# Four layers of an image network on eight cores: the signs and biases of the two convolutions change engines, the maxima contract over 128 rows, and filler products are added

## The chip, the cores and the metric

One Trainium2 chip, eight cores, two dies of four (cores 0 to 3 and 4 to 7). The same program runs on each core, and core c works on image c of a batch of eight; nothing is exchanged between them. The metric is the device time of the slowest core in microseconds (us). The median of three runs of the kernel before is 843.7 us (842.66 to 844.66).

## The reference

The input is (8, 64, 64, 64) in 32-bit floats: 64 channels and 4096 pixels per image. Four layers follow one another.

```
layer 0: xq = quantise(x); q,k,v = 1x1 convolutions to 32 channels; z = softmax(q k^T) v; x = quantise(xq + wp z + bp)
layer 1: q, k (32 channels), v (64) ; x = x + softmax(exp(-|q - k|^2 / 2 sigma^2)) v
layer 2: twice:  s  = sign(x + b_first)                       # +1 or -1
                 c  = conv3x3(s, mean|w| * sign(w)) * 0.25
                 x  = prelu(c + x + b_second, a) + b_third
layer 3: f, g (8 channels), h (64) ; x = gamma * h softmax(f^T g) + x
```

Each attention is 4096 by 4096 for every image.

## The kernel before

The program is written by hand, engine by engine, and a table of **slots** sets the order. `attention_step(slot)` gives the step of attention (a chunk of 128 keys against a block of 1024 queries, 128 steps a layer) that stands in a slot. `TASKS[slot]` holds the other work, laid down by the `lay_out_...` functions. TensorE does a task in its slot, ScalarE and GpSimd one slot later, VectorE two slots later; each engine does its instructions in that order and waits on semaphores. The tensors of an image are held as 128 rows (64 channels of two halves of a block) by 2048; a **block** j of four is 512 columns of it.

The stretches that the change touches are these.

**Maxima of the first block.** Layers 0 and 3 need, ahead of their attention, a bound on the largest score of each query. For block 0 there are 32 "wide maxima", each over 1024 keys: `wide_maximum` (L1159) makes one score tile of 512 keys and one difference tile, ScalarE takes the positive part of the difference (`find_excess`, L844) and VectorE adds it to the first and takes the maximum (L1261, one fused operation). A ring of three pairs of banks joins the three. Layer 0 uses three products over 96 rows (L1177 to L1179), layer 3 two over 64 rows (L1173, L1174; the left operands are `evens`, which lies in `unnorm`, and `negated`, which lies in `zt`). Then GpSimd splits the result (L671, L653, L655), TensorE turns it into rows (L964), and the scores begin (L1055).

**The mix and the two convolutions** (layer 2, in the middle). `mix_channels` (L975) reorders the result of layer 1, VectorE adds x (L1460). For each block, `half_of_signs` (L543) writes the signs of the upper half on VectorE and those of the lower half on GpSimd; ScalarE copies both, one image row lower, to the other 64 rows ("below", L755), so that two taps are contracted in one product. `convolve` (L989) waits for the copies of its own block and of the next. Behind it stand four operations in a row: the sum on VectorE (`after_conv`, L1410), the positive part of its negative on ScalarE (L817), the joining of the two on VectorE (`join`, L1418), and the third bias on ScalarE ("lift", L830), which writes `xm` (in `z0`) or, the second time, `x2`. Only then do the signs of the second convolution, or layer 3, go on from it.

**Tiles of layer 3.** `project_tiles` makes four products to one bank (L938) and two to the banks of `ps_m` (L944), which are single: ScalarE rounds them (L774, L776), VectorE finishes them (`finish_tiles`, L1392, L1395), and only then may the next block's L944 begin.

**Fillers.** `warm(count)` (L920) is a number of products of a tile of zeros (`nothing`) that nothing reads. Before, there are 12 of them at the start and twice 4 in the middle.

## Time and profile before

| what | value |
|---|---|
| median of three runs | 843.7 us |
| the profiled execution | 840.8 us |
| its span on the slowest core (core 1) | 838.2 us |
| spans of the eight cores | 833.8 to 838.2 us (core 2: 837.3) |
| granted clock, mean of the span | 0.948 to 0.960, core 1: 0.950 |
| TensorE busy | 765.9 us, 91% |
| VectorE, ScalarE, GpSimd busy | 60%, 72%, 73% |

The profile is of one execution. Times are counted from the first instruction of the core. A row of the timeline gives start, duration, engine, line, operation, result and operands with their shapes, how many were merged, and in brackets how long the engine had been idle and what ended that. TensorE shows as PE (products) and PEld (loading of the left operand); DVE is VectorE, ACT is ScalarE, POOL is GpSimd. The granted clock is 1.00 when TensorE runs at 2.4 GHz and 0.50 when it runs at 1.2 GHz. The start of products after one another shows the level as well: 512 columns follow each other in 0.21 or in 0.43 us.

### The profile page before, as it was taken

Reading aid. Unit: us, or ns where it says so; the run is one execution under the profiler, and the core shown is the slowest. Engines: PE = TensorE matmul, PEld = TensorE weight load, DVE = VectorE, ACT = ScalarE, POOL = GpSimd, SP = SyncE. Lnnn points to the kernel's source line nnn. Section 1 sums busy time; section 2 is a strip of 40 time slices with the busy share of each in tenths; the row PEclk is TensorE's granted clock in tenths of the full one; section 3 lists DMA queues with packets and bytes.
Section 4 is the critical chain, followed back from the end, with each engine's and each line's share of the span. In section 5 each row is a group of like instructions: output and inputs, shape, how many; then the busy total and the mean of one; then the engine's idle time right before and its main releaser. Section 6 shows DMA issues by size and latency. Waiting matters only on the chain.

```text
span 838.2 us, 13040 instructions; the slowest of 8 cores (833.8 to 838.2 us)
## 1 busy us (share of the span) xinstructions
PE 765.9 (91%) x4864; PEld 221.0 (26%) x4864; DVE 502.4 (60%) x735; ACT 603.3 (72%) x857; POOL 613.3 (73%) x415
## 2 busy tenths in 40 slices
PE   4789999999999899999999999767989989989997
PEld 1232333333333322222221221331222222222222
DVE  6777878768826664069230120357668888778372
ACT  1565666675687789999999999276646756657683
POOL 8606789779769876699799799460039888789595
PEclk9798999999999999999999999999569999999999
DMA  5102853935820000000000000000006818449142
GB/s 137 37 21 67 161 101 101 179 70 135 166 45 7 14 1 21 1 1 0 1 1 1 1 0 1 1 1 1 0 1 143 159 59 164 92 114 172 45 89 48
DMA packets 17630, 49.44 MB, mean 59 GB/s; under 512 B 3104, under 2 KB 5792, under 8 KB 17568
## 3 DMA queue, kind: packets, MB, share of 16 engines
q0 software_dynamic: 11520, 41.95, 24.3%
q1 hardware_dynamic: 6048, 6.67, 2.9%
q8 instruction: 38, 0.62, 0.3%
q14 instruction: 24, 0.20, 0.1%
HBM read 2.86 MB, written 1.05 MB: 5 GB/s over the span
## 4 chain that ended last, share of the span: by engine, by line
PE 65%; ACT 10%; issue 10%; DVE 8%; POOL 6%; DMA 1%; ACTq 0%; SPq 0%; DVEq 0%; POOLq 0%
PE ps_o L1108 21%; PE ps_s L1055 11%; PE ps_o L1084 8%; PE ps_m L1197 6%; POOL sum_p L694 4%; PE ps_s L1197 4%; ACT probs L868 3%; PE ps_d L1121 3%; ACT sim L888 2%; ACT probs L893 1%; PE ps_s L1173 1%; PE ps_s L1174 1%; DVE sim L1261 1%; PE ps_d L1150 1%; PE ps_d L956 1%
## 5 line engine op out<-in xcount | busy, mean ns | idle before, releaser
L694 POOL TENSOR_TENSOR sum_p<-sum_p,probs 128x1024 f32<-128x1024 f32 x171 | 429.0, 2509 | 36.9 <-ACT probs L893 17.6
L893 ACT ACTIVATE probs<-ps_s 128x512 f32<-128x512 f32 x512 | 277.0, 596 | 136.2 <-PE ps_s L1055 130.1
L1108 PE MATMUL ps_o<-probs,values 128*64 128x512 f32 x1024 | 280.0, 626 | 13.2 <-ACT probs L868 9.0
L1266 DVE TENSOR_REDUCE maxes<-ps_m 128x1 f32<-128x512 f32 x252 | 167.7, 685 | 32.4 <-PE ps_m L1197 28.9
L1055 PE MATMUL ps_s<-q,k 128*128 128x512 f16 x512 | 156.7, 387 | 4.2 <-ACT probs L893 2.9
L888 ACT ACTIVATE sim<-ps_s 128x1024 f32<-128x1024 f32 x128 | 130.2, 1093 | 6.9 <-PE ps_s L1055 6.7
L868 ACT ACTIVATE probs<-sim 128x2048 f32<-128x2048 f32 x64 | 126.9, 1982 | 1.6 <-PE ps_o L1108 1.5
L1266 DVE TENSOR_REDUCE maxes<-ps_s 128x1 f32<-128x512 f32 x132 | 90.7, 687 | 25.3 <-PE ps_s L1197 16.1
L1197 PE MATMUL ps_m<-k,q 96*128 96x512 f16 (+1 forms) x252 | 88.2, 399 | 3.3 <-DVE maxes L1266 2.8
L1084 PE MATMUL ps_o<-probs,values 128*32 128x256 f32 x1024 | 82.0, 392 | 0.3 <-ACT unnorm L755 0.3
L603 DVE COPY unnorm<-ps_o 128x512 f32<-128x512 f32 x4 | 2.8, 692 | 127.5 <-PE ps_d L1121 83.5
L1108 PEld LDWEIGHTS ps_o<-probs,values 128*64 128x64 f32 x1024 | 51.6, 136 | 100.8 <-issue 57.3
L714 POOL DMA_DIRECT2D sum_v<-probs x67 | 65.2, 982 | 17.6 <-ACT probs L893 13.0
L1055 PEld LDWEIGHTS ps_s<-q,k 128*128 128x128 f16 x512 | 37.2, 98 | 120.1 <-issue 44.6
L694 POOL TENSOR_TENSOR sum_p<-probs 128x1024 f32<-128x1024 f32 x12 | 29.3, 2443 | 51.6 <-ACT probs L893 35.6
L1515 DVE TENSOR_TENSOR sum_v<-sum_v,probs 128x1024 f32<-128x1024 f32 x26 | 51.0, 1960 | 24.4 <-ACT probs L893 15.9
L671 POOL TENSOR_SCALAR own<-own 128x8 f32<-128x8 f32 x8 | 3.9, 481 | 82.0 <-DVE own L1380 82.0
L1055 PE MATMUL ps_s<-k,q 32*128 32x512 f16 x256 | 51.9, 395 | 1.2 <-ACT probs L893 1.2
L1197 PE MATMUL ps_s<-k,q 96*128 96x512 f16 (+1 forms) x132 | 52.2, 395 | 0.6 <-DVE maxes L1266 0.4
L1197 PEld LDWEIGHTS ps_m<-k,q 96*128 96x128 f16 (+1 forms) x252 | 21.1, 95 | 75.5 <-DVE maxes L1266 65.2
L1261 DVE CUSTOM_DVE_ANT_0 sim<-ps_s,sim 128x512 f32<-128x512 f32 x44 | 30.1, 691 | 12.8 <-ACT sim L844 10.1
L844 ACT ACTIVATE sim<-ps_s 128x512 f32<-128x512 f32 x44 | 26.2, 597 | 13.8 <-PE ps_s L1179 7.6
(211 smaller groups left out, 735.1 us busy)
## 6 DMA issues: line engine op xcount, KB each, us to landing
sum_v<-probs POOLq DMA_DIRECT2D x80, 512.0 KB, 4.7
xin<-in_x SPq DMA_DIRECT2D x4, 256.0 KB, 7.4
out<-x SPq DMA_DIRECT2D x4, 256.0 KB, 3.5
q<-high SPq DMA_DIRECT2D x28, 32.0 KB, 1.9
k<-high SPq DMA_DIRECT2D x28, 32.0 KB, 1.9
x<-in_convn SPq DMA_DIRECT2D x1, 576.0 KB, 9.6
q<-low SPq DMA_DIRECT2D x14, 32.0 KB, 1.9
k<-low SPq DMA_DIRECT2D x14, 32.0 KB, 1.9
```

What stands on the lines that cost most here:

```text
L694: tt(total[:, :], other, probs_of(L, g), ALU.add).then_inc(pool_sum[L], 1)
L714: pool.dma_start(total, probs_of(L, g), accum_op=ALU.add).then_inc(queue_sum[L][chain], 16)
L868: act.activation(probs[:, to:to + 2, :], sim[:, at:at + 2, :], ACT.Exp).then_inc(probs_ready[1], 1)
L888: act.activation(sim[:, g % 4, :], s_tile(g), ACT.Exp).then_inc(sim_ready, 1)
L893: act.activation(probs_of(L, g)[:, bank(t)], landing(score_bank(L, g, t)), ACT.Exp)\
L1055: mm = pe.matmul(ps_s[:, at, :], keys, queries, start=True, stop=True)
L1084: mm = pe.matmul(ps_o[D * a:D * (a + 1), col:col + width], left, right[:, a * width:(a + 1) * width], start=(c == 0 and n == 0), stop=(las ...
L1108: mm = pe.matmul(ps_o[half(t), :], values[L][:, c, :], probs_of(L, g)[:, bank(t)], start=(c == 0), stop=(c == CHUNKS - 1))
L1197: pe.matmul(landing(at), left, right, start=True, stop=True).then_inc(max_ready[L], 1)
L1261: dve.tensor_tensor_reduce(excess(i), landing(pair_banks(i)[0]), excess(i), 1.0, LEAST, ALU.add, ALU.max, maxes[:, at:at + 1]).then_inc(ma ...
L1266: dve.tensor_reduce(maxes[:, at:at + 1], landing(max_bank(L, i)), AX.X, ALU.max).then_inc(max_taken[L], 1)
L1515: tt(total, other, probs_of(L, g), ALU.add).then_inc(vector_sum[L], 1)
```

## The change

Six things are changed together.

1. Both halves of the signs are written by VectorE; `below` waits for one semaphore and stands one slot earlier in the first convolution.
2. GpSimd, which wrote the lower halves, now adds the biases ahead of time: `sim[:, n % 4, HALF:]` becomes x + b_second + b_third while the products run.
3. The sum takes that in place of x. The positive part uses -(sum) + b_third, and the join writes `xm` or `x2` itself; the lift on ScalarE is gone. The join stands one slot later.
4. Wide maxima contract over 128 rows: for layer 0 the fourth 32 rows of the left operands are cleared (on VectorE, at the very start), for layer 3 the first 64 rows of `negated` and `evens` are cleared, on VectorE behind the first tile and on GpSimd.
5. The filler tile holds ones and is called `filler`. Fillers are added: 12 and 12 at the start, 8 ahead of the rows of layer 0's first block, 8 behind each convolution, and 8 in each of the last three `project_tiles`.
6. Two columns of constants change from sums to copies.

```diff
@@ lay_out_start, lay_out_middle
     for j, (slot, bank, at) in enumerate(((2, SPARE, 3), (2, SUMS, 5), (3, SPARE, 6), (4, SUMS, 7))):
+        if j == 2:
+            lay(slot, "warm", 12, 3)
         lay(slot, "qk", 0, j, bank)
...
+    lay(3, "warm", 12, 3)
...
-        lay(m + j + 1, "sign", 0, j)
-        lay(m + j + 2, "below", 0, j)
+        lay(m + j, "sign", 0, j)
+        lay(m + j + 1, "below", 0, j)
...
-            lay(s + 1, "join", i, j)
-            lay(s + 2, "lift", i, j)
+            lay(s + 1, "bend", i, j)
+            lay(s + 2, "join", i, j)
             if i == 0:
-                lay(s + 3, "sign", 1, j)
-                lay(s + 4, "below", 1, j)
+                lay(s + 2, "sign", 1, j)
+                lay(s + 3, "below", 1, j)
+    lay(m + 7, "warm", 8)
+    lay(m + 11, "warm", 8)
@@ GpSimd
-                        half_of_signs(pool, i, j, 1).then_inc(lower_signs[i], 1)
+                        n = i * BLOCKS + j
+                        if n:
+                            pool.wait_ge(based, n)
+                        if i:
+                            pool.wait_ge(conv_taken[0], j + 1)
+                        pool.wait_ge(*((x2_ready, j + 1) if i == 0 else (xm_ready, j + 1)))
+                        ts(sim[:, n % 4, HALF:BLOCK], (x2, xm)[i][:, bank(j)], v((V_B13, V_B23)[i]), 1.0, ALU.add, ALU.mult).then_inc(based, 1)
@@ ScalarE
-                    act.activation((t1, t2)[n % 2][:, :], sim[:, n % 4, 0:HALF], ACT.Relu, bias=v((V_N12, V_N22)[i]), scale=-1.0)\
-                        .then_inc(negative_ready, 1)
+                    act.activation((t1, t2)[n % 2][:, :], sim[:, n % 4, 0:HALF], ACT.Relu, bias=v((V_R13, V_R23)[i]), scale=-1.0)\
+                        .then_inc(bent, 1)
...
-                elif kind == "lift":
-                    i, j = of
-                    n = i * BLOCKS + j
-                    act.wait_ge(joined, n + 1)
-                    act.activation((xm, x2)[i][:, bank(j)], (t1, t2)[n % 2][:, :], ACT.Identity, bias=v((V_B13, V_B23)[i]))\
-                        .then_inc((xm_ready, x_ready[3])[i], 1)
@@ TensorE
                 reader[at] = (tile_ready, 2 * j + 1)
+                if j:
+                    warm(8, j)
                 into(MAX_BANK, MAX_BANK + 1)
...
-                    pe.matmul(landing(first), evens[half(1), queries], tile1[half(1), bank(keys)], start=True, stop=True)
-                    mm = pe.matmul(landing(second), negated[half(1), queries], tile1[half(1), bank(keys)], start=True, stop=True)
+                    pe.matmul(landing(first), evens[:, queries], tile1[:, bank(keys)], start=True, stop=True)
+                    mm = pe.matmul(landing(second), negated[:, queries], tile1[:, bank(keys)], start=True, stop=True)
...
+                    if L == 0 and j == 0:
+                        warm(8, SUMS)
                     pe.wait_ge(own_ready[L], j + 1)
@@ VectorE
+                    dve.memset(negated[0:2 * D, :], 0.0).then_inc(negated_ready[3], 1)
...
-                stt(sim[:, n % 4, 0:HALF], landing(at), v(V_SC1 + i), src[:, bank(j)], ALU.mult, ALU.add)\
+                stt(sim[:, n % 4, 0:HALF], landing(at), v(V_SC1 + i), sim[:, n % 4, HALF:BLOCK], ALU.mult, ALU.add)\
...
-                stt(part, part, v((V_NA1, V_NA2)[i]), sim[:, n % 4, 0:HALF], ALU.mult, ALU.add).then_inc(joined, 1)
+                stt((xm, x2)[i][:, bank(j)], (t1, t2)[n % 2][:, :], v((V_NA1, V_NA2)[i]), sim[:, n % 4, 0:HALF], ALU.mult, ALU.add)\
+                    .then_inc((xm_ready, x_ready[3])[i], 1)
...
-                    half_of_signs(dve, i, j, 0).then_inc(upper_signs[i], 1)
+                    for t in range(2):
+                        ins = half_of_signs(dve, i, j, t)
+                    ins.then_inc(signs_written[i], 1)
```

VectorE, in the first convolution, before, from the sum of block 0 to the signs of block 1 (`padded1` are the signs of the second convolution, L1410 is the sum, L1418 the join):

```order
L1410 SCALAR_TENSOR_TENSOR sim<-ps_s,vec,x2 128x512 [waits conv_ready0]
L543 TENSOR_SCALAR padded0<-x2,vec 64x8x64 [waits x2_ready]
L1418 SCALAR_TENSOR_TENSOR t1<-t1,vec,sim 128x512 [waits negative_ready]
L1410 SCALAR_TENSOR_TENSOR sim<-ps_s,vec,x2 128x512 [waits conv_ready0]
L1418 SCALAR_TENSOR_TENSOR t2<-t2,vec,sim 128x512 [waits negative_ready]
L1410 SCALAR_TENSOR_TENSOR sim<-ps_s,vec,x2 128x512 [waits conv_ready0]
L543 TENSOR_SCALAR padded1<-z0,vec 64x8x64 [waits xm_ready]
L1418 SCALAR_TENSOR_TENSOR t1<-t1,vec,sim 128x512 [waits negative_ready]
```

The same place after the change (L1426 is the sum, L1435 the join, L548 the signs):

```order
L1426 SCALAR_TENSOR_TENSOR sim<-ps_s,vec,sim 128x512 [waits based,conv_ready0] x2
L1435 SCALAR_TENSOR_TENSOR z0<-t1,vec,sim 128x512 [waits bent]
L548 TENSOR_SCALAR padded1<-z0,vec 64x8x64 [waits xm_ready] x2
L1426 SCALAR_TENSOR_TENSOR sim<-ps_s,vec,sim 128x512 [waits based,conv_ready0]
L1435 SCALAR_TENSOR_TENSOR z0<-t2,vec,sim 128x512 [waits bent]
L548 TENSOR_SCALAR padded1<-z0,vec 64x8x64 [waits xm_ready] x2
```

The sum of block 1 now stands ahead of the join of block 0, and the signs of a block stand right behind its join, with nothing of ScalarE between.

TensorE, in the tiles of layer 3, before, from block 1 to block 2:

```order
L938 MATMUL ps_o<-x2,wall 32x512 [waits x_ready_3,unnorm_ready_1]
L938 MATMUL ps_o<-x2,wall 32x512 x3
L944 MATMUL ps_m<-x2,wall 128x512 [waits tile_ready]
L944 MATMUL ps_m<-x2,wall 128x512
L938 MATMUL ps_d<-x2,wall 32x512 [waits x_ready_3,tile_ready]
L938 MATMUL ps_d<-x2,wall 32x512 x3
```

After the change (L944 is now the product that was L938, L952 the one that was L944, L926 a filler):

```order
L944 MATMUL ps_o<-x2,wall 32x512 [waits x_ready_3,unnorm_ready_1]
L944 MATMUL ps_o<-x2,wall 32x512 x3
L926 MATMUL ps_s<-filler 128x512 [waits conv_taken1]
L926 MATMUL ps_s<-filler 128x512 x7
L952 MATMUL ps_m<-x2,wall 128x512 [waits tile_ready]
L952 MATMUL ps_m<-x2,wall 128x512
L944 MATMUL ps_d<-x2,wall 32x512 [waits x_ready_3,tile_ready]
```

Eight fillers stand between the products of a block, ahead of the wait for the single banks.

TensorE at the start of layer 0, after the change, from the values of block 0 to the first maximum; before, the two rows of L926 are not there:

```order
L964 MATMUL ps_m<-wall,xq 128x64 x3
L926 MATMUL ps_s<-filler 128x512 x12
L933 MATMUL ps_d<-xq,wall 64x512 [waits x_ready_0,low_ready_0]
L933 MATMUL ps_d<-xq,wall 64x512
L926 MATMUL ps_s<-filler 128x512 x12
L1186 MATMUL ps_s<-k_0,q_0 128x512 [waits rows_cleared_0,negated_ready_0,placed_0_0]
```

A dozen fillers stands on each side of the projection of block 2.

## Rows read from the trace of the kernel before

**Rows 1.** The page: the chain that ended last, by engine.
```profile
PE 65%; ACT 10%; issue 10%; DVE 8%; POOL 6%; DMA 1%; ACTq 0%; SPq 0%; DVEq 0%; POOLq 0%
```

**Rows 2.** Stretches of core 1: length, busy time (and count) of each engine, granted clock, DMA.
```profile
28.00:33.40 5.40, 5.34 (x13) 1.85 (x14) 2.54 (x6) 1.82 (x4) 4.58 (x14) 0.50 0.17 44
...
587.00:612.00 25.00, 24.89 (x60) 5.99 (x58) 17.78 (x53) 15.93 (x27) 0.00 (x0) 0.50 0.00 0
...
616.00:624.00 8.00, 7.36 (x25) 2.78 (x26) 5.81 (x10) 3.15 (x6) 4.35 (x2) 0.50 0.01 2
```

**Rows 3.** Timeline of TensorE at the start, core 1.
```profile
22.74 1.16 PE L927 MATMUL ps_d<-xq,wall 64*64 64x512 f32 x4 [1.52 <-POOL xq L632]
...
28.06 0.59 PE L1177 MATMUL ps_s<-k,q 96*128 96x512 f16 x1 [4.16 <-DVE zt L1350]
```

**Rows 4.** The same of core 2.
```profile
9.64 4.23 PE L920 MATMUL ps_m<-nothing 128*128 128x512 f16 x12
...
20.22 1.97 PE L956 MATMUL ps_m<-wall,xq 128*128 128x64 f32 x8
...
25.89 0.61 PE L1177 MATMUL ps_s<-k,q 96*128 96x512 f16 x1
```

**Rows 5.** Timeline of TensorE, core 1: maxima, then first scores, of layer 0.
```profile
47.24 0.39 PE L1177 MATMUL ps_s<-k,q 96*128 96x512 f16 x1 [0.24 <-DVE maxes L1261]
...
49.68 0.38 PE L1177 MATMUL ps_s<-k,q 96*128 96x512 f16 x1 [0.25 <-DVE maxes L1261]
...
65.72 1.03 PE L1055 MATMUL ps_s<-q,k 128*128 128x512 f16 x2 [0.50 <-ACT q L755]
...
71.94 0.60 PE L1055 MATMUL ps_s<-q,k 128*128 128x512 f16 x2
...
73.48 0.60 PE L1055 MATMUL ps_s<-q,k 128*128 128x512 f16 x2
```

**Rows 6.** Signs by shape: count, busy us, mean ns, idle before.
```profile
L543 DVE TENSOR_SCALAR padded<-x,vec 64x512 bf16<-64x512 f32 x4 | 2.2, 541 | 0.1
...
L543 POOL TENSOR_SCALAR padded<-x,vec 64x512 bf16<-64x512 f32 x4 | 8.3, 2080 | 1.9 <-DVE x L1460 1.9
```

**Rows 7.** Timeline of the two convolutions, core 1.
```profile
545.06 1.90 PE L975 MATMUL ps_s<-cst,tab 128*64 128x64 f32 x32
...
547.63 1.51 PE L989 MATMUL ps_s<-padded,conv_w 128*64 128x512 bf16 x12 [0.67 <-ACT padded L755]
...
558.99 4.48 PE L989 MATMUL ps_s<-padded,conv_w 128*64 128x512 bf16 x24 [4.24 <-ACT padded L755]
...
562.89 1.05 ACT L755 ACTIVATE padded<-padded 64x1024 bf16<-64x1024 bf16 x1
562.90 0.75 DVE L1418 SCALAR_TENSOR_TENSOR t<-t,vec,sim 128x512 f32<-128x512 f32 x1 [0.40 <-ACT t L817]
...
563.97 0.72 ACT L830 ACTIVATE x<-t,vec 128x512 f32<-128x512 f32 x1
...
564.09 2.83 PE L989 MATMUL ps_s<-padded,conv_w 128*64 128x512 bf16 x24 [0.62 <-ACT padded L755]
```

**Rows 8.** Timeline of the tiles of layer 3, core 1.
```profile
576.64 1.13 PE L944 MATMUL ps_m<-x,wall 64*128 64x512 f32 x4 [0.66 <-DVE q L1395]
...
580.30 1.13 PE L944 MATMUL ps_m<-x,wall 64*128 64x512 f32 x4 [1.54 <-DVE q L1395]
```

**Rows 9.** Maxima of layer 3, core 1: first and last of 32.
```profile
583.83 0.69 DVE L1261 CUSTOM_DVE_ANT_0 sim<-ps_s,sim 128x512 f32<-128x512 f32 x1
...
612.88 0.69 DVE L1261 CUSTOM_DVE_ANT_0 sim<-ps_s,sim 128x512 f32<-128x512 f32 x1 [0.22 <-ACT sim L844]
```

**Rows 10.** The same of core 7: first and eleventh of 32.
```profile
583.42 0.69 DVE L1261 CUSTOM_DVE_ANT_0 sim<-ps_s,sim 128x512 f32<-128x512 f32 x1
...
591.46 0.69 DVE L1261 CUSTOM_DVE_ANT_0 sim<-ps_s,sim 128x512 f32<-128x512 f32 x1
```

**Rows 11.** A stretch of core 7, as in rows 2.
```profile
587.00:591.50 4.50, 3.68 (x19) 1.69 (x18) 3.37 (x11) 3.27 (x7) 0.00 (x0) 1.00 0.01 2
```

More of the change, by code:

```diff
@@ L357, in program @@
         ident = sb("ident", [P, P], F16)
-        nothing = sb("nothing", [P, HALF], F16)
+        filler = sb("filler", [P, HALF], F16)
         high = sb("high", [P, 2, HALF], F16)
@@ L516, in program @@
         x2_ready = sem("x2_ready")
-        upper_signs = [sem(f"upper_signs{i}") for i in range(2)]
-        lower_signs = [sem(f"lower_signs{i}") for i in range(2)]
+        signs_written = [sem(f"signs_written{i}") for i in range(2)]
         sign_ready = [sem(f"sign_ready{i}") for i in range(2)]
@@ L606, in _ @@
         def _(pool):
-            starts = [(nothing[:, :], 0.0), (ones[:, :], 1.0)]
+            starts = [(filler[:, :], 1.0), (ones[:, :], 1.0)]
             starts += [(parts[:, :, :], 0.0) for parts in (own_parts[0], own_parts[1], own_parts[3], key_parts)]
@@ L732, in _ @@
                     pool.wait_ge(z_ready[1], BLOCKS)
-                    pool.memset(evens[PARTS:P, :], 0.0).then_inc(negated_ready[3], 1)
+                    pool.memset(evens[PARTS:P, :], 0.0).then_inc(rows_cleared[3], 1)
+                    pool.wait_ge(rows_cleared[3], 1)
+                    pool.memset(evens[0:2 * D, :], 0.0).then_inc(rows_cleared[3], 1)
+                    pool.wait_ge(rows_cleared[3], 2)
                 if slot in OWN:
@@ L807, in task @@
                     act.activation(pixel_kq[:, t, :, :], pixel_kq[:, t, :, :], ACT.Square).then_inc(squared, 1)
-                elif kind == "join":
+                elif kind == "bend":
                     i, j = of
@@ L914, in into, with warm @@
                     pe.wait_ge(*value)
-            def warm(count):
-                into(MAX_BANK + 1)
+            def warm(count, at=MAX_BANK + 1):
+                into(at)
                 for _ in range(count):
-                    pe.matmul(landing(MAX_BANK + 1), nothing[:, 0:P], nothing[:, :], start=True, stop=True)
+                    pe.matmul(landing(at), filler[:, 0:P], filler[:, :], start=True, stop=True)
             def project(L, j, at):
@@ L1169, in wide_maximum @@
                 if i == 0:
[L1170 removed]
+                    pe.wait_ge(negated_ready[L], {0: 1, 3: 4}[L])
+                    pe.wait_ge(rows_cleared[L], 2)
                 queries = slice(qc * P, (qc + 1) * P)
                 if L == 3:
[L1173 to L1174 removed]
+                    pe.matmul(landing(first), evens[:, queries], tile1[:, bank(keys)], start=True, stop=True)
+                    mm = pe.matmul(landing(second), negated[:, queries], tile1[:, bank(keys)], start=True, stop=True)
                 else:
[L1176 removed]
+                    own, nearer, farther = q[L][:, queries], k[L][:, pixels(keys, 0)], k[L][:, pixels(keys, 1)]
                     pe.matmul(landing(second), own, farther, start=True, stop=False)
                     pe.matmul(landing(first), own, nearer, start=True, stop=True)
[L1179 removed]
+                    mm = pe.matmul(landing(second), negated[:, queries], nearer, start=False, stop=True)
                 mm.then_inc(max_ready[L], 1)
@@ L1282, in prepare @@
             def prepare():
+                dve.memset(q[0][PARTS:P, 0:BLOCK], 0.0).then_inc(rows_cleared[0], 1)
+                dve.memset(negated[PARTS:P, :], 0.0).then_inc(rows_cleared[0], 1)
                 dve.wait_ge(vec_loaded, 16)
@@ L1290, in prepare @@
                 tt(extremes[:, 0, :], extremes[:, 0, :], extremes[:, 1, :], ALU.max).then_inc(extremes_ready, 1)
-                for col, of in ((V_N11, V_B11), (V_N21, V_B21), (V_N12, V_B12), (V_N22, V_B22)):
+                for col, of in ((V_N11, V_B11), (V_N21, V_B21)):
                     ts(v(col), v(of), -1.0, None, ALU.mult)
@@ L1295, in prepare @@
                     ts(v(col), v(of), -1.0, 1.0, ALU.mult, ALU.add)
+                for col, of in ((V_R13, V_B13), (V_R23, V_B23)):
+                    dve.tensor_copy(v(col), v(of))
                 for col, of in ((V_B13, V_B12), (V_B23, V_B22)):
@@ L1415, in join @@
                 n = i * BLOCKS + j
-                dve.wait_ge(negative_ready, n + 1)
-                part = (t1, t2)[n % 2][:, :]
-                stt(part, part, v((V_NA1, V_NA2)[i]), sim[:, n % 4, 0:HALF], ALU.mult, ALU.add).then_inc(joined, 1)
+                dve.wait_ge(bent, n + 1)
+                if i:
+                    dve.wait_ge(based, BLOCKS)
+                stt((xm, x2)[i][:, bank(j)], (t1, t2)[n % 2][:, :], v((V_NA1, V_NA2)[i]), sim[:, n % 4, 0:HALF], ALU.mult, ALU.add)\
+                    .then_inc((xm_ready, x_ready[3])[i], 1)
             def prepare_convolution(i):
```

17 lines of the change are left out of this document (7 added, 10 removed).

## The prediction

> **What bounds the kernel now.** I read the page first. The chain that ended last is 65% TensorE [rows 1], so time is saved where TensorE's work gets shorter or is waited for less. Then the granted clock: its mean is 0.950 on core 1, and (1 - 0.950) / 0.5 of 838.2 us is 84 us at the lower level. The stretches show where: 28 to 33 us (maxima of layer 0), 587 to 612 (maxima of layer 3), 616 to 624 (first steps of layer 3) are wholly at 0.50 [rows 2], that is 1.2 GHz, though TensorE is busy for nearly all of each. Last the timeline of the three places that the change touches: the start, the convolutions, the tiles and maxima of layer 3. The steady attention of the three layers (some 700 us) isn't touched, so what these places gain or lose moves the end by as much.
>
> **Maxima of layer 3.** The rows tell two kinds of maxima apart. Triples over 96 rows at 1.2 GHz filled TensorE (5.34 of 5.40 us), and after them the clock rose: at 47 us it runs at 0.38 us a product [rows 2, 5]. Pairs over 64 rows filled it as well (24.89 of 25.00 us) and the clock stayed at 0.50 for all of it [rows 2]. Busy time was the same, so what differs is the kind of product, and rows in use is the one difference I can name. I take it that pairs over 128 rows behave at least as the triples over 96 did. The cleared rows are zeros; but the first dozen fillers of before were all zeros and took 4.23 us on core 2 [rows 4], where twelve at 0.43 would take 5.1, so the clock rose during products of zeros.
> What the level is worth: the 32 maxima took 29.05 us from first to last at the low level (core 1) [rows 9]. Core 7 was at 1.00 until 591.5 [rows 11] and did ten intervals, with the projection of values among them, in 8.04 us [rows 10]. I take 0.8 of that for the projection, which leaves 0.72 for one, just above the 0.69 that VectorE needs for it. 8.04 + 21 x 0.72 = 23.2. So **-5.9 us**. Bounds: 0 (clock stays low) and -5.9. The contraction costs nothing in time itself: the products over 96 rows at full clock last 0.38 to 0.39 us [rows 5] and follow at 0.21, and nothing shows rows adding to it.
> The Trainium skill (TensorE: Matmul & The Clock Gate, Part 1, What's actually happening) says that the gate is set by how busy the engine has been recently. This trace doesn't bear that out taken alone: the 25 us of rows 2 were full and stayed at 1.2 GHz. By that rule the added rows change nothing, and this term is 0; it is the second rival below.
>
> **The convolutions.** Before, the signs of a block wait for GpSimd, 2.08 us each, against 0.54 on VectorE [rows 6]. Products wait for the copy of the next block's signs, so GpSimd's four in a row pace the first convolution, and TensorE then idles 4.24 us before the second [rows 7]. Now the walk with durations of rows 6 and 7 (sum or join 0.67 of the 0.75 in the row and sign 0.42, the rest taken to lie under the next operation, positive part 0.72, copy 1.05, twelve products 1.5 alone and 1.33 in a row, 0.05 for a handover). Mixing ends at 546.96, so the first products start at 547.0 instead of 547.63; the copies are ready at 545.5, 547.1 and, for block 3 (x2 at 547.7, two signs, copy), 549.7. Products of the four blocks end at 548.5, 549.8, 551.3, 552.6. VectorE: sums 0 and 1 until 550.6, join 0 (the positive part waits behind the four copies on ScalarE, until 550.4) 551.3, signs 552.2, sum 552.9, join 1 553.6, signs 554.5, sum 555.2, join 2 555.9, signs 556.8, join 3 557.5, signs 558.4; copies end at 553.3, 555.6, 557.9, 559.5. VectorE is now what paces it. The second convolution starts at 555.7 and its blocks end at 557.2, 559.4, 561.1, 562.4, where before the last ended at 564.09 + 2.83 = 566.9: **-4.5 us**. The eight fillers ahead of it (1.73 at full clock) stand in the idle time from 552.6 to 555.7 and cost nothing; at 1.2 GHz they take 3.4 and end 0.3 late.
> The eight behind it aren't covered: x2 of block 0 is ready at 561.0 and the tiles could start at 562.4: **+1.7 us**.
> The biases on GpSimd are 128 x 512 32-bit operations that the rows don't show; between one sign (2.08) and nothing, they are off the path unless the join's signs on VectorE are slowed by them. Rows 6 bound that: 0.54 against the 0.42 that I used, for 16 signs some 8 of which are on the path: **+0.7** (bounds 0 and 8 x 0.54 = 4.3, each sign doubled).
> The Trainium skill (SBUF — State Buffer, Who interferes with whom) says that VectorE and GpSimd share a pair of ports by an exclusive lock, and that the later one blocks fully. No row here has a sign blocked for a whole GpSimd operation: with GpSimd at work on signs all through, VectorE's mean is 0.54 [rows 6]. By the rule the sum would move toward the upper bound just given.
>
> **Tiles of layer 3.** One round of the single banks is 3.66 us (580.30 - 576.64) at full clock [rows 8]. In one round TensorE now has four small products (1.0), eight fillers (1.7) and its own 1.13: 3.8, so 0.2 more than the round for two blocks. VectorE gets a memset (I take 0.4, no row) and the last join (0.67) between tile 0 and tile 1; that costs some +0.4. Against it: from the first L944 to the first maximum the trace of before has 583.83 less 566.9, 16.9 us, for what is 4 rounds and some 1 us (15.6) at full clock, so -1.3 or more comes back if the fillers keep the clock up here. In sum +0.2 x 2 + 0.4 - 1.5 = **-0.7**. Other end, if they are cold: 2.0 + 3.4 + 2.0 = 7.4 a round, +3.7 each for three.
>
> **The start.** On core 1 the maxima begin at 28.06, after 1.52 and 4.16 us of idle time [rows 3]. Two dozens of fillers at full clock are 5.2: they fit. The reward is that the maxima run at 0.81 (three in 49.68 - 47.24) instead of 1.28 (three products at 0.43) for the 5.4 us of rows 2: 4.2 of them, **-2.0 us**. On core 2 the clock had fallen before, so the values took 1.97 and ended at 22.2, and the maxima began at 25.89 [rows 4]. There the first dozen takes about 4.7 (rows 4 show 4.23 for one in which the clock rises), then projection 1.1 and dozen 2.6: maxima at 30.6, 4.7 late, less some 1.4 for their pace: **+3.3**. The clock's phase differs from core to core and run to run, and the slowest core counts.
> Before the rows of block 0 of layer 0, eight fillers stand in 2 us of idle time. After it the scores at 65.72 and 71.94 are three steps apart, 2.07 each, and the next takes 1.54 [rows 5]: **-1.6 us** if the clock now stays up.
> The first steps of layer 3 at 0.50 (8 us) [rows 2] get no filler ahead of them, and the idle time before them stays: 0.
>
> **Sum.** Core 1: -5.9 - 4.5 + 1.7 + 0.7 - 0.7 - 2.0 - 1.6 = -12.3. A core that begins as core 2 did has +3.3 in place of -2.0: -7.0. Core 1's span of 838.2 becomes 825.9, core 2's of 837.3 becomes 830.3, which is 7.9 below the slowest of before. Which of the two kinds ends last is chance over eight cores; I take about the middle, **-10.2**. The profiled execution was 840.8 us, so 830.6; the median of three was 843.7, 2.9 above it, so the forecast is **833.5 us**.
>
> **Rivals.**
> - *The start costs more than it gives* (838 to 841 at most). If a core holds 1.2 GHz through both dozens, these take 10.2 and the projection 2.0, and its maxima begin at 34.4, 8.5 us late. -10.2 - 2.5 + 8.5 is -4: 839. Against it: the first dozen raised the clock inside itself.
> - *The maxima of layer 3 stay at 1.2 GHz* (rows don't matter, or zeros don't count). Then -10.2 + 5.9 = -4.3: 839.4. For it: the skill's rule, and full pairs that never rose. Against: the full triples.
> - *Fillers at 1.2 GHz stand on the path* (slower). The mechanism is one: eight fillers of 0.43 in each of three rounds of the tiles, +11, and 1.7 more behind the convolution. With the convolutions' -4.5, and the low clock also in the maxima, the sum is about +8: 852. It decides from the point where fewer than one round in three runs at full clock. Against it: a row of fillers is what raised the clock at the start.
> - *More than the forecast*: no core begins like core 2, so that the slowest gains all of core 1's -12.3, and the clock is also kept up in short gaps between the maxima of layer 0, some 2 us that no row here shows: 829.4.
>
> **Numbers.** Forecast 0.66 (829.5 to 837.5), bad start 0.1, low maxima 0.13, slower 0.04, more 0.07. That the change does nothing measurable would need two of these at once. The range, 828.5 to 839.5, takes in most of the rivals on the faster side. A difference of 0.2% (1.7 us) is about what can be told from none: faster by that 0.94, same 0.02, slower 0.04.
>
> **What would show it.** The granted clock at 1.00 in the maxima of layer 3, and first to last in 23 to 24 us; if it is 0.50 there, the reading of rows in use is wrong. GpSimd without any sign, VectorE filled from 550 to 559, the wait of 4.24 us before the second convolution gone, and its last product 4 to 5 us earlier after the mix. A round of the tiles at 3.8. The first maximum of layer 0 not later than before on most cores, and the clock at 1.00 from there; a core where it begins at 30 us or later is the bad start. Steps of layer 3's start still at 0.50. The forecast is wrong if the slowest core's gain in the middle is under 7 us, or if the start costs it more than 3.

## The result and the profile after the change

The changed kernel takes 832.6 us, the median of four runs (831.2 to 833.9); the kernel before took 843.25 beside it (842.7 to 844.7). The ratio is 0.9871, with a 95% interval of 0.9845 to 0.9897: 10.9 us faster (8.7 to 13.1). The forecast was 833.5. The total was met, in part by luck: the convolutions gave less than their term, the start of layer 3 was put at nothing and cost time, and the start of the program gave more than its terms; the three nearly cancelled. Comparisons leave out executions in which one die ran disturbed, so some medians below rest on two or three runs.

Besides the slowest core, the mean over the eight cores is used below, since it doesn't hang on the one core that fared worst. It was 837.7 before (20 runs), and is 827.4 after (4 runs): 10.3 less. The slowest core is 3.4 above the mean after, and was 3.6 above it before.

The page of the kernel after, profiled on core 1 (832.1 us): busy time, granted clock in 40 slices, and the chain that ended last, which answers to [rows 1]:

```profile
PE 766.9 (92%) x4936; PEld 224.8 (27%) x4936; DVE 508.1 (61%) x746; ACT 598.3 (72%) x849; POOL 605.3 (73%) x416
...
PEclk9999999999999999999999999989969999999999
...
PE 63%; issue 11%; ACT 10%; DVE 9%; POOL 7%; DMA 1%; ACTq 0%; DVEq 0%; SPq 0%; POOLq 0%
```

The mean granted clock of core 1 went from 0.950 to 0.977, and the one place where the page still shows it well below full is the start of layer 3 (the 6). Where each stage went, in us, as means over the eight cores of the two profiles:

| stage | before | after | difference |
|---|---|---|---|
| until the first maximum of layer 0 | 26.5 | 27.0 | +0.5 |
| from there to the first score | 38.0 | 34.6 | -3.4 |
| from there to the mix | 473.2 | 470.3 | -2.9 |
| mix to the last product of the convolutions | 27.9 | 26.4 | -1.4 |
| from there to the first maximum of layer 3 | 17.5 | 18.5 | +1.0 |
| the 32 maxima, first to last | 28.8 | 23.0 | -5.8 |
| last maximum to the end | 224.5 | 226.2 | +1.6 |

Stretches of core 1 after, in the columns of [rows 2]. The rows at 28 us and 580 us answer to its first two, the one at 604 to its third:

```profile
28.00:33.40 5.40, 4.74 (x22) 1.73 (x21) 3.92 (x12) 3.59 (x6) 4.62 (x13) 1.00 0.17 44
...
580.00:602.00 22.00, 17.76 (x67) 4.67 (x66) 19.05 (x61) 17.73 (x31) 0.00 (x0) 1.00 0.00 1
604.00:617.50 13.50, 12.47 (x48) 4.21 (x50) 7.35 (x12) 5.05 (x10) 6.47 (x4) 0.50 0.01 1
659.00:661.50 2.50, 2.50 (x10) 0.40 (x8) 1.09 (x3) 0.28 (x1) 2.26 (x1) 0.50 0.93 177
686.00:689.00 3.00, 3.00 (x10) 0.41 (x8) 1.98 (x4) 1.09 (x2) 1.50 (x3) 0.50 0.97 209
740.50:743.50 3.00, 3.00 (x11) 0.59 (x12) 1.70 (x4) 0.90 (x2) 2.08 (x2) 0.50 0.95 216
```

Both kinds of maxima run at 1.00 now, and VectorE (19.05 of 22 us) sets their pace. Behind them core 1 spends 13.5 us at the low level, and falls again three times in the steady attention of layer 3.

**Maxima of layer 3**, core 1, first and last of 32, as in [rows 9]:

```profile
579.44 0.69 DVE L1272 CUSTOM_DVE_ANT_0 sim<-ps_s,sim 128x512 f32<-128x512 f32 x1
...
602.42 0.69 DVE L1272 CUSTOM_DVE_ANT_0 sim<-ps_s,sim 128x512 f32<-128x512 f32 x1
```

22.98 us in place of 29.05, and within 0.02 of that on all eight cores.

**The start and the first scores**, TensorE of core 1, as in [rows 3, 5]:

```profile
19.57 1.41 PE L964 MATMUL ps_m<-wall,xq 128*128 128x64 f32 x8
20.82 2.75 PE L926 MATMUL ps_s<-filler 128*128 128x512 f16 x12
23.50 1.08 PE L933 MATMUL ps_d<-xq,wall 64*64 64x512 f32 x4
24.51 2.76 PE L926 MATMUL ps_s<-filler 128*128 128x512 f16 x12
27.72 0.38 PE L1186 MATMUL ps_s<-k,q 128*128 128x512 f16 x1 [0.45 <-issue]
...
63.26 0.61 PE L1063 MATMUL ps_s<-q,k 128*128 128x512 f16 x2 [0.77 <-ACT q L769]
...
67.23 0.60 PE L1063 MATMUL ps_s<-q,k 128*128 128x512 f16 x2
...
68.78 0.60 PE L1063 MATMUL ps_s<-q,k 128*128 128x512 f16 x2
```

Both dozens ran at full clock (2.75 and 2.76 us) and ended ahead of the first maximum. The step between scores is 1.55 from 67.23 on, where [rows 5] had 2.07.

**The convolutions**, core 2 (whose clock stayed up), against [rows 6, 7]:

```profile
533.38 1.31 DVE L548 TENSOR_SCALAR padded<-x,vec 64x512 bf16<-64x512 f32 x2
533.52 0.90 POOL L762 TENSOR_SCALAR sim<-x,vec 128x512 f32<-128x512 f32 x1 [0.98 <-DVE x L1478]
...
548.90 1.51 PE L997 MATMUL ps_s<-padded,conv_w 128*64 128x512 bf16 x12 [2.10 <-ACT padded L769]
...
551.70 1.51 PE L997 MATMUL ps_s<-padded,conv_w 128*64 128x512 bf16 x12 [1.28 <-ACT padded L769]
...
553.83 2.83 PE L997 MATMUL ps_s<-padded,conv_w 128*64 128x512 bf16 x24 [0.62 <-ACT padded L769]
...
556.60 1.90 PE L926 MATMUL ps_m<-filler 128*128 128x512 f16 x8
...
558.42 1.06 PE L944 MATMUL ps_d<-x,wall 64*32 64x512 f32 x8
559.42 1.13 PE L952 MATMUL ps_m<-x,wall 64*128 64x512 f32 x4
```

A pair of signs takes 1.31 us with GpSimd's bias beside it. The copies come every 2.80 us (548.90 to 551.70), and the second convolution waits for each. Behind it the eight fillers stand on the path.

**The tiles**, core 1, as in [rows 8]: the rounds are 3.89, 4.41 and 3.88 us.

```profile
563.73 1.13 PE L952 MATMUL ps_m<-x,wall 64*128 64x512 f32 x4
...
567.62 1.13 PE L952 MATMUL ps_m<-x,wall 64*128 64x512 f32 x4
...
572.03 1.13 PE L952 MATMUL ps_m<-x,wall 64*128 64x512 f32 x4 [0.46 <-DVE q L1410]
...
575.91 1.13 PE L952 MATMUL ps_m<-x,wall 64*128 64x512 f32 x4
```

### The profile page after: what moved, and what is told of

Its sections match the earlier page's. It is cut to its first block, busy times and chain, and to the rows that moved or that the text cites. A ratio compares the mean times of both kernels' runs of the same rounds, so it can differ in the third digit from the quotient of the medians.

```text
span 832.1 us, 13195 instructions; the slowest of 8 cores (821.7 to 832.1 us)
## 1 busy us (share of the span) xinstructions
PE 766.9 (92%) x4936; PEld 224.8 (27%) x4936; DVE 508.1 (61%) x746; ACT 598.3 (72%) x849; POOL 605.3 (73%) x416
## 4 chain that ended last, share of the span: by engine, by line
PE 63%; issue 11%; ACT 10%; DVE 9%; POOL 7%; DMA 1%; ACTq 0%; DVEq 0%; SPq 0%; POOLq 0%
PE ps_o L1116 21%; PE ps_s L1063 10%; PE ps_o L1092 8%; PE ps_m L1206 6%; POOL sum_p L699 5%; ACT probs L874 4%; PE ps_s L1206 4%; PE ps_d L1129 3%; ACT sim L894 2%; ACT probs L899 1%; DVE sim L1272 1%; ACT sim L850 1%; DVE padded L548 1%; DVE maxes L1277 1%; PE ps_d L964 1%
## 5 line engine op out<-in xcount | busy, mean ns | idle before, releaser
L1277 DVE TENSOR_REDUCE maxes<-ps_m 128x1 f32<-128x512 f32 x252 | 167.5, 685 | 32.8 <-PE ps_m L1206 28.9
L1063 PE MATMUL ps_s<-q,k 128*128 128x512 f16 x512 | 154.9, 383 | 4.5 <-ACT probs L899 2.9
L1277 DVE TENSOR_REDUCE maxes<-ps_s 128x1 f32<-128x512 f32 x132 | 90.7, 687 | 26.2 <-PE ps_s L1206 16.3
L719 POOL DMA_DIRECT2D sum_v<-probs x67 | 67.3, 1013 | 17.6 <-ACT probs L899 11.5
L1063 PEld LDWEIGHTS ps_s<-q,k 128*128 128x128 f16 x512 | 36.9, 97 | 119.2 <-issue 44.0
L1092 PEld LDWEIGHTS ps_o<-probs,values 128*32 128x32 f32 x1024 | 20.3, 108 | 51.9 <-issue 38.1
```

Of the source, the lines that this page charges most:

```text
L719: pool.dma_start(total, probs_of(L, g), accum_op=ALU.add).then_inc(queue_sum[L][chain], 16)
L1063: mm = pe.matmul(ps_s[:, at, :], keys, queries, start=True, stop=True)
L1092: mm = pe.matmul(ps_o[D * a:D * (a + 1), col:col + width], left, right[:, a * width:(a + 1) * width], start=(c == 0 and n == 0), stop=(las ...
L1277: dve.tensor_reduce(maxes[:, at:at + 1], landing(max_bank(L, i)), AX.X, ALU.max).then_inc(max_taken[L], 1)
```

## Experiments

Twelve further kernels stand below the changed one. "Mean core" is the mean of the eight spans over a kernel's runs.

| kernel | median | ratio, 95% interval | mean core |
|---|---|---|---|
| changed | 832.6 | 0.9871 (0.9845 to 0.9897) | 827.4 |
| changed, maxima of layer 3 over 64 rows | 837.5 | 0.9932 (0.9908 to 0.9956) | 832.9 |
| changed, no added fillers | 832.2 | 0.9869 (0.9847 to 0.9891) | 828.1 |
| changed, bias behind its signs | 832.9 | 0.9864 (0.9827 to 0.9901) | 826.9 |
| changed, fillers ahead of layer 3's rows | 830.1 | 0.9847 (0.9823 to 0.9871) | 825.3 |
| changed, no added fillers, maxima of layer 3 over 64 rows | 839.7 | 0.9954 (0.9935 to 0.9973) | 834.6 |
| before, 128 rows alone | 835.3 | 0.9899 (0.9864 to 0.9934) | 831.1 |
| changed, bias and layer 3 fillers | 829.0 | 0.9821 (0.9792 to 0.9851) | 823.3 |
| the same without 8 behind the convolutions | **827.2** | **0.9800 (0.9768 to 0.9831)** | 822.0 |
| that without the tiles' fillers | 827.6 | 0.9815 (0.9781 to 0.9848) | 821.5 |
| that without the 8 between the convolutions | 830.2 | 0.9841 (0.9814 to 0.9869) | 823.3 |
| changed, no dozens at the start | 832.5 | 0.9870 (0.9843 to 0.9898) | 827.5 |
| changed, fillers of zeros | 832.8 | 0.9880 (0.9849 to 0.9911) | 827.5 |

### The rows in use: taken back, and alone

```diff
-                    pe.matmul(landing(first), evens[:, queries], tile1[:, bank(keys)], ...)
+                    pe.matmul(landing(first), evens[half(1), queries], tile1[half(1), bank(keys)], ...)
-                    mm = pe.matmul(landing(second), negated[:, queries], tile1[:, bank(keys)], ...)
+                    mm = pe.matmul(landing(second), negated[half(1), queries], tile1[half(1), bank(keys)], ...)
```

> The changed kernel, but the two products of a wide maximum of layer 3 contract over rows 64 to 127 again. Theory (the products over more rows keep the clock up): the clock falls to 0.50 within the first few maxima of layer 3 and stays there until the scores, the 32 maxima take 27 to 29 us from first to last instead of 22.98, and the median is 4 to 6 us above the changed kernel's 832.6. Rival (the fillers in the tiles ahead of them are what keeps the clock up, the rows do nothing): maxima in 23 us, median 832.6 within 1.5.

The other way round, the 128 rows and their clearing (in layer 0 too) were put into the kernel before, and nothing else:

> The kernel before with the wide maxima over 128 rows alone. Theory: the 32 maxima of layer 3 take 23.0 us from first to last, 6.1 less, with the clock at 1.00, and this is the largest single part of the change: median about 837.5 (843.4 less 6). Rival: the rows raise the clock only together with the fillers ahead of the tiles; then the maxima take over 26 us on some cores, and the median stays above 840.

With everything else of the change in place and 64 rows, the maxima take 28.0 to 28.9 us and the mean core is 5.5 longer. With the rows alone they take 23.33 us on all cores, and the mean core is 6.4 shorter (831.1, where the kernel before had 837.5 beside it); the median, 835.3, rests on two runs. A stretch of each, the taken back first (core 4), then alone (core 1), in the columns of rows 2:

```profile
583.00:610.00 27.00, 24.20 (x66) 5.99 (x65) 19.05 (x56) 15.59 (x27) 0.65 (x3) 0.50 0.00 1
```

```profile
586.00:606.00 20.00, 15.96 (x62) 4.41 (x62) 16.99 (x53) 15.67 (x29) 0.00 (x0) 1.00 0.00 0
```

The 64-row products fill TensorE to 90% and stay at 0.50; the 128-row ones fill it to 80% and stay at 1.00. These two shares aren't alike, since a product takes twice as long at 0.50. The fair pair is the first 4 us of the maxima, where both kinds start at full clock: the taken back kernel (core 4), then the changed one (core 1):

```profile
578.85:582.85 4.00, 3.31 (x12) 0.72 (x12) 3.59 (x12) 3.06 (x6) 0.00 (x0) 1.00 0.01 2
```

```profile
579.45:583.45 4.00, 3.34 (x12) 0.93 (x13) 3.56 (x12) 3.03 (x6) 0.00 (x0) 1.00 0.01 2
```

TensorE was as busy in one as in the other, with no pause above 0.5 and 0.6 us. Over 64 rows the clock fell at 583, over 128 rows it didn't. This holds on every core: in the three profiles with 64-row maxima (24 cores) the clock was low for 18 to 28 us of them, in the eleven with 128-row maxima (88 cores) never. The rule of the Trainium skill (TensorE: Matmul & The Clock Gate, Part 1, What's actually happening) that the gate follows how busy the engine has been would give both kinds one level; the measured levels differ. What counts here as well is how many rows a product uses, also where half the rows of its left operand hold zeros. The rival of low maxima falls.

### The fillers: none, of zeros, and stage by stage

Without any added filler (all that the fifth point of the change adds taken back; the tile holds ones):

> The changed kernel without any of the added fillers (those of before, 12 and twice 4, stay). Theory: maxima of layer 0 begin at the low clock as before, so the first score comes at 63 to 65 us instead of 60 to 63.5; the clock falls at 62 to 65 us again; in the middle the fillers' 1.9 us behind the convolutions is saved but the tiles run partly at 1.2 GHz. Maxima of layer 3 still 23 to 24 us on most cores. Median 3 to 5 us above the changed kernel's 832.6. Rival (fillers stand on the path as much as they help): within 1.5 of it.

The median is the same (832.2 against 832.6), and the mean core 0.7 longer. So the 72 added fillers brought next to nothing in sum, though they moved every stage: without them the first score comes 1.9 us later on the mean, the way from there to the mix is 473.5 us in place of 470.3, the tiles' first product to the single banks comes 27.2 us after the mix in place of 29.2, and the last maximum to the end is 223.3 in place of 226.2. A stretch ahead of the mix at the low level, here on core 5 of this kernel, was there on seven of eight cores before the change, on none after it, and on four here:

```profile
535.00:538.00 3.00, 2.75 (x10) 0.54 (x6) 1.91 (x3) 0.00 (x0) 0.00 (x0) 0.50 0.00 0
```

Ones or zeros:

```diff
-            starts = [(filler[:, :], 1.0), (ones[:, :], 1.0)]
+            starts = [(filler[:, :], 0.0), (ones[:, :], 1.0)]
```

> The changed kernel with the filler tile full of zeros in place of ones; nothing that is read depends on it. Theory: what the fillers hold doesn't matter to the clock, so every stage is as in the changed kernel: first score at 60 to 64 us, 470 us to the mix, 44.45 us to the first maximum on most cores, and a median of 832.6 within 1.5 us. Rival: products of zeros count less; then the clock falls in the stages with fillers, as without them: a first score at 62 to 65, 473.5 us to the mix, and low stretches in the tiles.

Means of 34.4 us from the first maximum to the first score (34.6 with ones), the maxima in 22.98 and 827.5 for the mean core: what the fillers hold makes no difference that these runs can tell.

Without the two dozens at the start, the eight ahead of the rows kept:

```diff
-        if j == 2:
-            lay(slot, "warm", 12, 3)
...
-    lay(3, "warm", 12, 3)
```

> The changed kernel without the two dozens of fillers at the start; the eight ahead of the first rows of layer 0, and all others, stay. The recorded step: the dozens are worth 2.0 us (the first maxima run at full clock), the eight 1.6 us. Then the first score comes some 2 us later than in the changed kernel (60.1 to 63.6 there), at 62 to 65.6, the clock stays up behind it, and the median is near 834.5. Rival: the eight alone keep the clock up from the maxima on; then the first score is later still, but from it to the mix the time is 470 us as in the changed kernel. Other rival: it needs the dozens for the whole of it, and from the first score to the mix the time is 473.5 us, as without all added fillers.

The first score comes at 62.9 on the mean (61.7 with the dozens, 63.6 without any added filler, 64.6 before). So the dozens give 1.3 us there, the eight 0.6, and the last 1.0 came without a filler. From there to the mix it is 470.5: the eight alone keep the clock up behind the first scores, and the stretch ahead of the mix doesn't come back on seven of the eight cores. The start itself was cold, on this kernel's core 3:

```profile
24.50:30.50 6.00, 4.16 (x10) 1.49 (x11) 3.73 (x7) 2.00 (x4) 5.48 (x9) 0.50 0.19 50
```

The expected 834.5 was missed; the median is 832.5. The mean core is unchanged (827.5): what is lost at the start comes back behind the maxima of layer 3, where this kernel spends 224.8 us against 226.2.

### The convolutions: alone, and the bias at another time

The signs, biases and joins without the added fillers and without the 128 rows in layer 3. The maxima of layer 0 still contract over 128 rows here, so what this kernel gains ahead of the mix isn't the convolutions':

> The change to signs, biases and joins alone: no added fillers, the maxima over 64 rows of layer 3 as before. Theory: in the changed kernel the last product of the convolutions ends 26.0 us after the mix begins, against 27.4 to 28.1 before, since a pair of signs on VectorE takes 1.31 us while GpSimd adds its bias. So the convolutions alone are worth 1.4 to 2.1 us here, and the median is about 841.5. Rival (the recorded step): the convolutions are worth 4.5 us, hidden in the changed kernel by the fillers; then the last product ends 23.1 us after the mix begins and the median is near 839.

The last product ends 26.2 to 26.4 us after the mix on seven cores, and never at 23.1. That is the theory's stage; the median (839.7) lies between the two. The mean core is 2.9 shorter than that of the kernel before beside it (837.5); from the mix to the last product it gained 1.4.

In the changed kernel GpSimd may add a block's bias as soon as x is there, at the very time at which VectorE writes that block's signs. Here it waits for the signs instead:

```diff
-                        pool.wait_ge(*((x2_ready, j + 1) if i == 0 else (xm_ready, j + 1)))
+                        pool.wait_ge(signs_written[i], j + 1)
```

> The changed kernel, but GpSimd adds the bias of a block only when both signs of the block are written, so that it doesn't run beside them. Theory (the second sign of each pair is held back by GpSimd's bias, 1.31 us for a pair): a pair takes 0.85 to 0.95 us, from the start of the mix to the last product of the second convolution passes 23 to 24 us instead of 26.0 (core 2), and the median falls by 1.5 to 3. Rival (a sign over the lower half is slow by itself): pairs stay at 1.3 us, median same; or the joins take the collision in place of the signs and nothing is gained.

A pair and its bias, second convolution, core 3 of this kernel:

```profile
544.39 0.98 DVE L548 TENSOR_SCALAR padded<-z,vec 64x512 bf16<-64x512 f32 x2
...
545.56 0.69 POOL L762 TENSOR_SCALAR sim<-z,vec 128x512 f32<-128x512 f32 x1 [2.97 <-DVE padded L548]
```

The pair takes 0.98 in place of 1.31 and the bias 0.69 in place of 0.90. The last product of the convolutions ends 24.16 us after the mix on every core (26.0 at best with the bias beside), and the first maximum comes at 42.6 in place of 44.45. So 1.8 us of the missing gain were the two engines at work at once. By itself this doesn't show in the median (832.9): behind the maxima this kernel spent 228.8 us on the mean, 2.6 more than the changed one, for the reason shown next.

### The steps behind the maxima of layer 3

TensorE waits 2.7 us there for GpSimd's parts of the result, and then runs products over 32 rows. Core 1 after the change:

```profile
604.37 0.62 PE L972 MATMUL ps_m<-ident,own_parts 128*32 128x128 f16 x8 [2.72 <-POOL own_parts L660]
...
605.84 0.60 PE L1206 MATMUL ps_m<-k,q 32*128 32x512 f16 x1 [0.31 <-DVE k L1402]
...
609.55 1.98 PE L1116 MATMUL ps_o<-probs,values 128*64 128x512 f32 x4
```

Twelve fillers were put into that wait:

```diff
-                    if L == 0 and j == 0:
-                        warm(8, SUMS)
+                    if j == 0:
+                        warm(8 if L == 0 else 12, SUMS)
```

> The changed kernel with 12 more fillers ahead of the rows of block 0 of layer 3, where TensorE waits 2.7 us for GpSimd. Theory (the clock falls in this wait and in the products over 32 rows behind it, and costs the slowest core up to 5 us): the first steps of layer 3 run at 1.00 or are low for a shorter time, from the last maximum to the end passes 222 to 224 us on every core instead of 224 to 230, median 3 to 5 lower. Rival (the products over 32 rows bring the clock down whatever stands ahead): low from about 604 as before, only later; median same within 1.5 or up to 0.5 worse for the 12 products.

Core 4 of this kernel, the fillers in their place, and the stretch that is at 0.50 in the changed kernel:

```profile
602.69 2.75 PE L926 MATMUL ps_o<-filler 128*128 128x512 f16 x12 [0.28 <-ACT sim L850]
605.37 0.41 PE L972 MATMUL ps_m<-ident,own_parts 128*32 128x128 f16 x8
...
604.00:617.00 13.00, 11.61 (x68) 4.03 (x67) 9.74 (x17) 6.79 (x13) 7.83 (x7) 1.00 0.00 1
```

On three cores the clock doesn't fall there at all, and on the others the low stretch is 3 to 10 us; the median falls by 2.4 and the mean core by 2.1. The expected 222 to 224 us from the last maximum to the end was reached on three cores only: the mean is 225.2 against 226.2 in the two profiles. Half of the low time just behind the maxima is gone (4.7 us on the mean against 8.9); that of the steady attention isn't. Twelve fillers take 2.75 us, just the wait.

What is left of the differences behind the maxima is in the short low stretches of the steady attention. Each of the 112 cores of the fourteen profiles was read for its time at the low level, in the first 25 us behind the last maximum and from there on. A line through them gives 221.5 us + 0.18 of the early low time + 0.50 of the later one, with a spread of 0.9 us. It is a line through what happened, no experiment. Core 1 after the change has 13.7 and 10.2 us (229.7 us to the end), core 2 has 6.8 and 3.4 (224.9). A microsecond at the low level in the steady part costs a half: TensorE bounds it. Where a core has none of it, as core 4 of the next kernel, which needs 221.8, it looks so:

```profile
607.50:810.00 202.50, 192.65 (x1200) 47.30 (x1202) 149.31 (x204) 137.09 (x254) 172.00 (x107) 1.00 0.53 111
```

### Put together

Both edits, the later bias and the twelve fillers:

> The changed kernel with two edits together: twelve fillers ahead of the own rows of block 0 of layer 3, and GpSimd's bias behind the signs of its block instead of beside them. Theory: the two add, since they act in different stages: from the mix to the first maximum 42.6 us (44.45 without the later bias), and from the last maximum to the end 223.5 to 227.7 (224 to 230 without the fillers); median about 828.3. Rival: the slowest core is set by the short stretches of low clock in the steady attention of layer 3, which fall differently from run to run; then an earlier start is lost on some core and the median stays at 830.

From the mix to the first maximum 42.6 us on every core, 225.5 to the end on the mean, and a mean core of 823.3, 4.1 below the changed kernel. In their stages the two add. In the mean core the single edits had given 0.5 and 2.1, 2.6 together, and the rest is of the size by which the steady attention alone moves a kernel. Then the eight fillers behind the second convolution were left out:

```diff
-    lay(m + 11, "warm", 8)
```

> As the version with both edits, and without the eight fillers behind the second convolution. Theory: these eight stand on the path (1.8 us from the last product of the convolution to the tiles in the changed kernel), so the first maximum comes 1.8 us earlier, 40.8 us after the mix begins; median 1.8 below that version, about 826.5. Rival: without them the clock falls in the tiles, where a stretch at 0.50 cost some 1.6 us in the kernel without added fillers; then there is no gain.

The first maximum comes 40.8 us after the mix on every core, 1.83 earlier, and the clock stays up in the tiles. The median is 827.2, the best of all, 16 us under the kernel before (0.9800). The difference from the changed kernel is 5.4 us. From this version the tiles' fillers were left out:

```diff
-                if j:
-                    warm(8, j)
```

> The best version so far (later bias, twelve fillers ahead of the rows of layer 3, none behind the second convolution) without the eight fillers in each of the last three rounds of the tiles. Theory: these keep the clock up and cost 0.2 a round; without them the clock falls at about 573 us for 6 us, and the first maximum comes 42.5 us or later after the mix begins, against 40.8; median 1 to 2 us above 827.2. Rival: with the earlier convolutions the clock stays up by itself; then the rounds take 3.66 us and the first maximum comes at 40.2.

The low stretch comes on seven cores, and the first maximum at 40.6 (one core), 41.5 (four) or 43.7 (three), 42.2 on the mean. A round and the stretch of core 3:

```profile
565.30 2.08 PE L949 MATMUL ps_m<-x,wall 64*128 64x512 f32 x4 [2.52 <-DVE q L1407]
...
565.00:575.00 10.00, 9.03 (x27) 3.46 (x28) 4.22 (x5) 3.54 (x5) 0.00 (x0) 0.50 0.00 0
```

The stage is 1.4 worse, as the theory had it, but the time isn't: 827.6, and a mean core of 821.5 against 822.0. The steps behind the maxima took 224.1 in place of 225.8. So the fillers of the tiles can't be shown to pay. The ones between the convolutions, left out of the best version:

```diff
-    lay(m + 7, "warm", 8)
```

> The best version so far without the eight fillers ahead of the second convolution too, so that no added filler stands in the convolutions. Theory: these eight fill a wait of TensorE and cost nothing where they stand; without them TensorE idles from the end of the first convolution to the second, some 3.3 us, and the clock falls at about 553 us for 6 us, which ends the convolutions 0.3 to 2 us later; median 0 to 2 us above 827.2. Rival: VectorE sets the pace there, and a low clock costs TensorE only time in which it would wait; then the convolutions end 24.2 us after the mix begins, as before, and only the tiles may start cold.

The clock falls at 547 to 550 us on all eight cores. On the four where it stays low for 6.5 us, as in this row of core 0, the convolutions end at 24.9 to 25.0, and on the other four at 24.17:

```profile
549.00:555.50 6.50, 5.58 (x28) 2.65 (x30) 5.09 (x9) 4.33 (x5) 2.42 (x3) 0.50 0.00 0
```

That is 0.4 us on the mean, and so much these eight are shown to give: they stand in idle time, cost nothing, and keep the clock up. The mean core is 1.3 longer and the median 830.2, but most of that lies behind the maxima (227.0 us to the end against 225.8), and that the eight bring it isn't shown.

## Why the prediction came out as it did

**Maxima of layer 3, -5.9: right.** -5.8 on the mean, -6.1 on core 1, and the reading of rows in use is shown both ways. It is the largest single term.

**Convolutions, -4.5, and signs slowed, +0.7: the step that failed.** Together they were to end the last product 3.8 us earlier; it was 1.9 on six cores (26.0 against a mean of 27.9) and 1.4 on the mean. The mechanism was as told: GpSimd has no signs, the wait of 4.24 us is 2.10, and VectorE sets the pace. The size of a pair of signs was wrong. The walk took 2 x 0.42 = 0.84 us; alone it is 0.98, and with a bias beside it 1.31. The +0.7 priced the second of these from the row of before in which GpSimd wrote signs meanwhile (0.54 each), and took the lower end of its bounds (0 to 4.3); eight times the difference of 0.12 is 1.0 in any case, not 0.7. Eight pairs at 0.33 are 2.6, of which 1.84 lie on the path, as the later bias shows; eight times the 0.14 left are 1.1, and with them 24.16 becomes the 23.1 of the walk. That the whole rest is this 0.14 is worked out, not shown. The rule of the Trainium skill (SBUF — State Buffer, Who interferes with whom) pointed to the right side: the pull is larger than the sum allowed. The signs of core 2 after the change (shortest, median and longest in ns) show that it is the second of a pair that is held, 0.82 us in place of 0.48:

```profile
L548 DVE TENSOR_SCALAR padded<-x,vec x8: 478/650/821, 533.4 to 540.1; 64x512 bf16<-64x512 f32 x8
```

In the first pair it ends at 534.69, 0.27 us behind the bias (533.52 and 0.90), and the bias is itself longer by 0.21. That fits a block by the later engine as far as these rows go; the whole costs less than the two operations one after the other, and whether one is blocked for all of the other they can't tell.

**Fillers behind the convolution, +1.7: right**, 1.83. **Tiles, -0.7: right**, -0.9 from the first product to the single banks to the first maximum, though the rounds are 3.9 and 4.4, not 3.8.

**The start, -2.0 or +3.3, and the clock behind the first scores, -1.6: larger than said.** No core was of the bad kind: the first maximum came at 27.0 in place of 26.5 on the mean. From there to the first score 3.4 us were gained, since on five cores the clock also stayed up near 51 us, and on all among the rows. About 1.0 of this came without fillers: that stretch takes 37.0 us in the kernel before with 128 rows alone and 36.9 in the changed one without fillers, against 38.0; the prediction gave the 128 rows of layer 0 no term. From the first score to the mix 2.9 us were gained in place of 1.6. The rest isn't the stretch ahead of the mix: core 7 before didn't have it and took 473.5 us, as the others did. It is mostly one in the middle, here on core 1 before:

```profile
293.50:296.50 3.00, 3.00 (x16) 0.75 (x14) 1.07 (x2) 3.00 (x4) 2.56 (x5) 0.50 0.00 0
```

Six cores had it before and took 473.5 to 473.8, and two hadn't and took 471.9. After the change core 0 alone has it and takes 471.8, the others 469.9 to 470.6. At 1.7 a core that is 1.1 of the mean, and leaves 1.8 for the 1.6 of the forecast. Why it comes on a core is open. In sum -5.8 on the mean where the two kinds of core were given -3.6 and +1.7.

**First steps of layer 3, 0: wrong in sign.** "The idle time before them stays" was right; that the low stretch would stay as it was, was not. Before, the clock was already low when these steps began, and rose at 622 to 628 us. Now the steps start at 1.00 and fall into the low level 1 to 4 us later, for 6.8 us on five cores and 10.2 to 13.7 on three, and the later attention has 5.5 us of it on the mean in place of 3.8. That is +1.6 on the mean and up to +4.4 on core 1. Why the low stretches of the steady attention come on one core and not on another wasn't settled: no experiment here moves them alone.

So the -10.2 of the forecast meets the -10.3 of the mean core by luck, with a sum that has -3.8 for -1.4, 0 for +1.6, and too little for the start. The rivals of a bad start, of low maxima and of fillers at 1.2 GHz did not come about; the one that asked for more (829.4) did not either, though one half of it, the clock kept up among the maxima of layer 0, came on five cores. The version with two edits more comes to 829.0 by other means.

## What to carry to other kernels

Where TensorE's clock is low though it is full, look at the rows that the products use before adding work: clearing the other half of the operands brought 6 us, and 72 fillers next to nothing. A filler paid here only in a wait that exists anyway and is as long as it is; the eight behind the convolution cost their 1.8 us in full. Where work moves from one engine to another, as the signs here, what the first engine gets in their place should not run at the same moment: one wait moved the bias behind the signs, and gave 1.8 us in its stage.

## What the runs showed of the hardware

- Among maxima over 64 rows the clock fell from 1.00 to 0.50 on all 24 cores profiled, with TensorE busy for 3.31 of the first 4.00 us (one core read); among those over 128 rows, half of the left operand's rows zeros, it stayed at 1.00 on all 88, with 3.34 of 4.00.
- Fillers of zeros keep the clock up like fillers of ones (mean core 827.5 and 827.4).
- A pair of 64 x 512 signs on VectorE takes 0.98 us, and 1.31 with a 128 x 512 addition of GpSimd beside it: the second sign goes from 0.48 to 0.82, and the addition from 0.69 to 0.90.
- In a part that TensorE bounds, a microsecond at 0.50 went with 0.5 us of time, by a line through 112 cores; just behind the maxima with 0.18.
